# A linear-attention and spiking-FFN block on one core: another sequence on every engine, other lags and PSUM banks

**Trace summary.** How to read it: one execution, slowest core, us unless ns; L and a number is a source line. 1 busy time by engine, 2 the same in 40 slices (tenths; PEclk the granted TensorE clock), 3 DMA queues, 4 the chain that set the end, 5 groups by cost and what they waited for, 6 DMA issues and landing times.

```text
span 268.3 us, 7495 instructions
## 1 busy us (share of the span) xinstructions
PE 226.6 (84%) x2504; PEld 164.9 (61%) x2504; DVE 196.5 (73%) x589; ACT 178.7 (67%) x361; POOL 140.3 (52%) x402
## 2 busy tenths in 40 slices
PE   2245687979999999999999999999999989897730
PEld 0223445557777777777777777777777757575630
DVE  0323557586898989898989888888898887956621
ACT  2222356578787878787878797878787867674330
POOL 3101222244353848484848484848484747574654
PEclk9995559799999999999999999999999999999975
DMA  7103313213130313131423231322222130000010
GB/s 224 46 21 116 104 52 93 68 33 110 31 108 23 119 52 110 54 106 41 119 63 98 67 94 42 118 74 87 77 83 83 59 100 23 1 22 20 2 39 20
DMA packets 24165, 18.81 MB, mean 70 GB/s; under 512 B 3136, under 2 KB 23744, under 8 KB 24128
## 3 DMA queue, kind: packets, MB, share of 16 engines
q1 hardware_dynamic: 23696, 17.12, 21.1%
q10 hardware_dynamic: 432, 1.22, 1.5%
HBM read 12.03 MB, written 6.29 MB: 68 GB/s over the span
## 4 chain that ended last, share of the span: by engine, by line
PE 78%; DVE 7%; ACT 4%; issue 4%; DMA 3%; POOL 2%; POOLq 0%; SPq 0%; ACTq 0%
PE wide L862 11%; PE wide L850 11%; PE wide L655 8%; PE wide L680 6%; PE wide L797 6%; PE wide L774 6%; PE wide L730 4%; PE wide L760 3%; PE wide L670 3%; PE wide L830 3%; DMA xin<-in_x_dram 3%; PE wide L645 3%; PE wide L737 2%; PE wide L810 2%; DVE nmax_q L955 2%
## 5 line engine op out<-in xcount | busy, mean ns | idle before, releaser
L955 DVE TENSOR_REDUCE nmax_k<-wide 128x16 f32<-128x1024 f32 x32 | 39.2, 1224 | 14.5 <-PE wide L680 14.4
L386 POOL TENSOR_SCALAR var<-mv 128x2 f32<-128x2 f32 x64 | 15.6, 243 | 55.2 <-DVE mv L938 52.4
L955 DVE TENSOR_REDUCE nmax_q<-wide 128x16 f32<-128x1024 f32 x32 | 38.9, 1216 | 0.4 <-PE wide L680 0.4
L388 POOL TENSOR_TENSOR rstd<-var,neg_half 128x2 f32<-128x2 f32 x48 | 34.3, 714 | 4.0
L862 PE MATMUL wide<-cst,hsq 128*128 128x128 f32 x256 | 33.3, 284 | 2.2 <-ACT hsq L592 2.2
L541 ACT ACTIVATE eq_t<-wide 128x1024 f32<-128x1024 f32 x32 | 32.6, 1020 | 2.9 <-PE wide L737 2.9
L549 ACT ACTIVATE ek<-wide 128x1024 f32<-128x1024 f32 x32 | 32.9, 1028 | 2.4 <-PE wide L760 2.3
L862 PEld LDWEIGHTS wide<-cst,hsq 128*128 128x128 f32 x256 | 30.1, 193 | 4.4 <-ACT hsq L592 2.8
L850 PE MATMUL wide<-x_t,wfc_t 128*128 128x256 f32 x128 | 31.1, 386 | 0.6 <-ACT x_t L580 0.6
L427 POOL CAST parts_k<-nmax_k 128x16 bf16<-128x16 f32 x32 | 6.3, 197 | 45.8 <-DVE nmax_k L955 45.8
L1033 DVE SCALAR_TENSOR_TENSOR cnt<-y_sb,cnt 128x256 f32<-128x256 f32 x64 | 28.0, 437 | 2.2
(11 more groups left out here) (103 smaller groups left out, 489.9 us busy)
## 6 DMA issues: line engine op xcount, KB each, us to landing
stack<-parts_dram SPq DMA_DIRECT2D x128, 64.0 KB, 2.3
xin<-in_x_dram SPq DMA_DIRECT2D x16, 128.0 KB, 2.5
parts_dram<-hi SPq DMA_DIRECT2D x16, 128.0 KB, 1.8
parts_dram<-lo SPq DMA_DIRECT2D x16, 128.0 KB, 1.9
out_dram<-xo SPq DMA_DIRECT2D x16, 128.0 KB, 1.9
cst<-in_rest_dram ACTq DMA_DIRECT2D x1, 768.0 KB, 5.9
cst<-in_front_dram SPq DMA_DIRECT2D x1, 321.0 KB, 4.4
ind<-in_indicator_dram ACTq DMA_DIRECT2D x1, 256.0 KB, 6.4
```

Source lines behind the costliest of these rows:

```text
L388: pool.tensor_tensor(rstd[k][p][:, :], var[k][:, :], exponent[:, :], ALU.pow).then_inc(s_rstd[k], 1)
L955: dve.tensor_reduce(nm[:, t, :], w.rearrange("p (h m) -> p h m", h=H), AX_X, ALU.max, negate=True).then_inc(s_done[t], 1)
```

**Timings so far.**

| | before |
|---|---|
| time, median of 3 runs | 268.64 us (268.45 to 270.34) |
| the profiled execution's own time, and its span | 270.14 us, 268.3 us |
| busy: PE, PEld | 226.6 us (84%), 164.9 us (61%) |
| busy: DVE, ACT, POOL | 196.5 us (73%), 178.7 us (67%), 140.3 us (52%) |
| chain of waits that ended last, by engine | PE 78%, DVE 7%, ACT 4%, issue 4%, DMA 3%, POOL 2% |
| HBM read, written | 12.03 MB, 6.29 MB |

**Computes.**

```python
h = layernorm(x)
q, k, v = split_heads(h @ qkv_w.T + qkv_b)              # 16 heads of 8
def features(a):                                       # FAVOR+: 64 random features per head
    dn = a / sqrt(8)
    comb = einsum("bhnd,md->bhnm", dn, projection_matrix) - 0.5 * sum(dn * dn)
    comb = comb - max(comb, axis=-1)
    return exp(comb) / sqrt(64) + 1e-6
qp, kp = features(q), features(k)
kv = einsum("bhnm,bhnv->bhmv", kp, v)
out = einsum("bhnm,bhmv->bhnv", qp, kv) / (einsum("bhnm,bhm->bhn", qp, sum_n(kp)) + 1e-6)
x = x + layernorm(merge_heads(out) @ proj_w.T + proj_b)
y = square(relu(x @ W_fc.T)) @ W_proj.T                  # 128 -> 512 -> 128
# five steps: mem = 0.9 * mem + y - (mem > 1); spike = mem > 1
x = x + layernorm(sum(spikes) / 5)
```

**Patch.** The same operations are issued in another sequence on TensorE, ScalarE, VectorE, GpSimd and in the DMA queue. Several change their lag: the q, k products move from t-1 to t, the q features from t-2 to t-1, the output's transposes and projection and the first FFN product one step nearer to their batch. The loop has 23 steps in place of 25. The PSUM banks are given out anew, and the waits that protect them with them. TensorE's list has 9 changes of tile shape per step in place of 14.

```diff
 XT = (4, 4)
-QK = (1, 1)
-V = (2, 2)
-FQ0 = (2, 2)
-FQ1 = (2, 2)
-PQT = (0, 0)
-FT0 = (6, 6)
+QK = (4, 4)
+V = (5, 5)
+FQ0 = (4, 4)
+FQ1 = (6, 6)
+PQT = (1, 1)
+FT0 = (4, 4)
 FT1 = (6, 6)
-FK0 = (0, 0)
-FK1 = (6, 6)
-PKT0 = (3, 3)
-PKT1 = (2, 0)
-KV = (5, 5)
-KVT = (5, 5)
-OUT = (4, 4)
-TROUT = (5, 5)
-ATT = (4, 4)
-PROJ = (4, 4)
-X1T = (3, 3)
+FK0 = (6, 6)
+FK1 = (2, 2)
+PKT0 = (0, 0)
+PKT1 = (0, 0)
+KV = (1, 1)
+KVT = (1, 1)
+OUT = (1, 1)
+TROUT = (1, 1)
+ATT = (0, 0)
+PROJ = (0, 0)
+X1T = (0, 0)
 FF1 = (2, 2)
...
-        STEPS = NB + 9
+        STEPS = NB + 7
...
             for t in range(STEPS):
-                store_lo(t - 2)
-                store_out(t - 9)
                 load_x(t)
                 stack_hi(t - 2)
                 stack_lo(t - 2)
+                store_out(t - 7)
                 store_hi(t - 1)
+                store_lo(t - 1)
...
                 pool.wait_ge(s_mv[k], 2 * (b + 1))
+                wait(pool, s_rstd[k], b)
...
             for t in range(STEPS):
+                rstd_x(t)
                 rstd_spikes(t - 7)
                 output(t - 7)
-                rstd_x(t)
+                rstd_proj(t - 4)
                 inverse_var_x1(t - 5)
-                rstd_proj(t - 4)
+                split_k(t - 2, 1)
                 split_k(t - 2, 0)
-                split_k(t - 2, 1)
                 split_q(t - 2)
...
             for t in range(STEPS):
+                exp_q(t - 4, 0)
+                exp_q(t - 4, 1)
+                copy_kv(t - 4)
                 copy_x_t(t - 1)
                 if t == 1:
                     other_weights()
-                exp_k(t - 3, 0)
-                scale_y(t - 6)
+                square(t - 6)
+                copy_v(t - 2)
                 add_kv_sum(t - 4)
-                copy_parts_k(t - 3, 1)
                 copy_x1_t(t - 5)
                 high_parts(t - 1)
+                copy_parts_k(t - 3, 1)
+                scale_y(t - 6)
+                copy_parts_k(t - 3, 0)
                 exp_k(t - 3, 1)
+                copy_att_t(t - 4)
+                exp_k(t - 3, 0)
                 copy_parts_q(t - 3)
                 rectify(t - 5)
-                copy_att_t(t - 4)
-                square(t - 5)
-                exp_q(t - 3, 1)
-                copy_v(t - 1)
-                copy_kv(t - 3)
                 scale_x(t)
-                exp_q(t - 3, 0)
...
             def x_transposes(b):
...
-                wait(pe, s_xnt, upto(b))
-                wait(pe, s_x1, 2 * upto(b - 3))
+                wait(pe, s_lo, 2 * upto(b))
+                wait(pe, s_maxq[0], upto(b - 1))
+                wait(pe, s_expq[0], upto(b - 2))
...
             def qk_products(b):
...
-                wait(pe, s_lo, 2 * upto(b))
-                wait(pe, s_expk[0], upto(b - 1))
+                wait(pe, s_xnt, upto(b + 1))
...
             def v_products(b):
...
-                wait(pe, s_vsb, upto(b))
-                wait(pe, s_maxq[1], upto(b - 1))
-                wait(pe, s_ptk_sb[1], upto(b - 1))
-                wait(pe, s_relu, upto(b - 3))
+                wait(pe, s_maxq[0], upto(b))
+                wait(pe, s_expq[0], upto(b - 1))
...
             def q_features(b, t):
                 if t == 0:
-                    wait(pe, s_vsb, upto(b + 2))
-                    wait(pe, s_maxq[1], upto(b))
-                    wait(pe, s_relu, upto(b - 2))
+                    wait(pe, s_lo, 2 * upto(b + 2))
+                    wait(pe, s_vsb, upto(b + 1))
+                    wait(pe, s_expq[0], upto(b - 1))
+                    wait(pe, s_ysb, 2 * upto(b - 3))
                 else:
-                    wait(pe, s_maxq[0], upto(b + 1))
-                    wait(pe, s_ptk_sb[0], upto(b + 1))
+                    wait(pe, s_expk[0], upto(b))
...
             def k_features(b, t):
                 if t == 0:
-                    wait(pe, s_lo, 2 * upto(b + 2))
-                    wait(pe, s_expk[0], upto(b))
-                    wait(pe, s_ptq_sb, upto(b))
+                    wait(pe, s_maxq[1], upto(b + 1))
+                    wait(pe, s_expq[1], upto(b))
                 else:
-                    wait(pe, s_expq[0], upto(b))
+                    wait(pe, s_expk[1], upto(b))
+                    wait(pe, s_relu, upto(b - 2))
...
             def q_parts_transposes(b):
...
-                wait(pe, s_expk[0], upto(b + 1))
-                wait(pe, s_ptk_sb[1], upto(b + 1))
+                wait(pe, s_att, upto(b))
...
             def q_features_t(b, half):
...
                 if half == 0:
-                    wait(pe, s_expq[1], upto(b + 1))
+                    wait(pe, s_maxq[0], upto(b + 2))
+                    wait(pe, s_expq[0], upto(b))
+                    wait(pe, s_ysb, 2 * upto(b - 2))
                 else:
-                    wait(pe, s_expk[1], upto(b + 1))
+                    wait(pe, s_maxq[1], upto(b + 2))
+                    wait(pe, s_expk[0], upto(b + 1))
...
             def k_parts_transpose(b, t):
...
                 if t == 0:
-                    wait(pe, s_maxq[0], upto(b + 1))
+                    wait(pe, s_ptk_sb[1], upto(b + 1))
                 else:
-                    wait(pe, s_expk[0], upto(b + 1))
-                    wait(pe, s_maxq[1], upto(b + 1))
+                    wait(pe, s_ptk_sb[0], upto(b))
+                    wait(pe, s_x1t_sb, upto(b - 1))
...
             def kv_product(b):
...
-                wait(pe, s_att, upto(b))
+                wait(pe, s_ptq_sb, upto(b + 1))
...
             def out_product(b):
...
-                wait(pe, s_xnt, upto(b + 4))
-                wait(pe, s_x1, 2 * upto(b))
+                wait(pe, s_kvb, upto(b + 1))
...
             def out_transposes(b):
...
-                wait(pe, s_kvb, upto(b + 1))
-                wait(pe, s_ysb, 2 * upto(b - 1))
+                wait(pe, s_outt, 2 * upto(b + 1))
...
             def att_transposes(b):
...
-                wait(pe, s_outt, 2 * upto(b + 1))
+                wait(pe, s_ptk_sb[0], upto(b + 2))
+                wait(pe, s_x1t_sb, upto(b))
...
             def x1_transposes(b):
...
-                wait(pe, s_maxq[1], upto(b + 3))
-                wait(pe, s_relu, upto(b))
+                wait(pe, s_x1, 2 * upto(b + 1))
...
             def ffn_in(b):
...
-                wait(pe, s_maxq[1], upto(b + 3))
-                wait(pe, s_ptk_sb[1], upto(b + 3))
-                wait(pe, s_x1t_sb, upto(b + 1))
+                wait(pe, s_expk[1], upto(b + 3))
...
             def ffn_out(b):
...
-                wait(pe, s_kvb, upto(b + 3))
-                wait(pe, s_att, upto(b + 2))
+                wait(pe, s_vsb, upto(b + 5))
+                wait(pe, s_expq[0], upto(b + 3))
...
-                qk_products(t - 1)
-                if t == 1:
+                q_features_t(t - 3, 0)
+                kv_product(t - 3)
+                k_features(t - 2, 1)
+                q_features_t(t - 3, 1)
+                v_products(t - 1)
+                kv_transposes(t - 3)
+                x1_transposes(t - 4)
+                x_transposes(t)
+                k_features(t - 2, 0)
+                out_product(t - 3)
+                qk_products(t)
+                if t == 0:
                     other_weights()
-                k_parts_transpose(t - 3, 1)
-                x1_transposes(t - 5)
-                out_transposes(t - 4)
-                k_subtraction(t - 3, 1)
-                q_parts_transposes(t - 3)
-                ffn_in(t - 5)
-                att_transposes(t - 4)
-                kv_product(t - 3)
-                q_features_t(t - 3, 1)
-                projection(t - 4)
-                v_products(t - 1)
-                k_features(t - 2, 0)
-                kv_transposes(t - 3)
-                q_features_t(t - 3, 0)
-                q_features(t - 2, 0)
                 ffn_out(t - 5)
+                k_parts_transpose(t - 2, 1)
+                out_transposes(t - 3)
                 k_parts_transpose(t - 2, 0)
-                k_features(t - 2, 1)
-                x_transposes(t)
+                k_subtraction(t - 2, 1)
                 k_subtraction(t - 2, 0)
-                q_features(t - 2, 1)
-                out_product(t - 3)
+                q_features(t - 1, 0)
+                att_transposes(t - 3)
+                q_parts_transposes(t - 2)
+                ffn_in(t - 4)
+                projection(t - 3)
+                q_features(t - 1, 1)
 
         @block.vector
         def _(dve):
...
                 stats(3, b, [cnt[b % 2][0][:, t * D:(t + 1) * D] for t in range(NT)])
 
             for t in range(STEPS):
-                residual(t - 5)
-                max_k(t - 3, 1)
-                max_q(t - 3, 1)
-                count_spikes(t - 6)
-                divide(t - 4)
+                max_k(t - 3, 0)
+                stats_x(t)
+                if t == 0:
+                    stacked_projection()
+                stats_spikes(t - 7)
+                stats_x1(t - 5)
```

(32 more changed lines are left out.)

**Effect.** Slower: a run takes 0.95% more time than it did.

| | before | after |
|---|---|---|
| median time | 268.54 us (266.66 to 270.34, 4 executions) | 270.84 us (269.68 to 271.83, 4 executions) |
| ratio | | 1.0095, 95% interval 1.0056 to 1.0135 |
| the profiled execution's own time, and its span | 270.14 us, 268.3 us | 269.68 us, 267.9 us |
| busy: PE, DVE, ACT | 226.6, 196.5, 178.7 us | 223.9, 200.6, 178.1 us |
| from one pair of kv transposes to the next, mean of the 11 steps from about 68 to about 214 us | 13.25 us | 13.41 us |

The change makes the kernel 0.95% slower, where 2.6% faster was forecast. The two profiled executions are at opposite ends of their sets: the one of before is the slowest of its four, the one of after the fastest. So their spans differ by 0.4 us the other way, and the traces are read for the steps.

What follows compares the result with a forecast made beforehand. TensorE was taken to set the time, busy 59.79 of 60 us. 268.6 less 9.6 for fewer tile-shape changes plus 2.4 for new waits gives about 261.5 us, range 254 to 268; faster by over 1% 0.77.

Steps and rivals of the forecast that it cites:

- The price of a change of tile shape: On TensorE's path, 0.15 us for one change seen, 0.12 us estimated as mean; five fewer give 9.6 us over 16 batches.
- the term for new waits: TensorE waiting for VectorE's maximum before reused q-feature banks and the exponential before v: 0.15 us a step, 2.4 us in all.
- The other side: Stack loaded about 8 us ahead of its reader, VectorE's delays added; 0.9 us a step gives 273 us; slower 0.11.
- Fill and drain: Filling and draining keep about their length: a batch still passes from first transposes to second FFN product in about five steps.

**Why the prediction was wrong.**

It forecast 261.5 us from five changes of tile shape fewer at 0.12 us, less 0.15 us a step of new waits. The kernel took 270.84 us, 0.95% more than before.

**Main cause of the slowdown.** In the new order the stack of split q and k values, which the feature matmuls read, arrives too late. Its eight loads stand in one queue behind the load of x, which waits for a buffer until the residual of five batches before is done. With a sixth x buffer, and nothing else changed, the kernel took 265.3 us, 1.2% less than before and 5.5 us less than the changed kernel; the same buffer in the kernel before did nothing (268.4 us). With x early but the stack held back further than in the changed kernel, it took 273.9 us. So the late stack turns a gain of 1.2% into a loss of 0.95%. It is not the whole miss: 265.3 us is still 3.8 us above the forecast, and for that a second cause is named below.

**The price of a change of tile shape was right.** The trace of before gave 0.15 us for one pair, and 0.12 was taken. With the kv transposes put ahead of a group of k features in the kernel before, which takes away two changes, the three groups around them became 0.24 us shorter, so 0.12 us each. The Trainium skill, "TensorEngine Tiling (Array Packing)", section "Key Properties", says that a change of tiling mode drains TensorE; by that, each one costs, and the trace agrees, with 0.12 us. That swap shortened the step by 0.18 us, but the median time by only 0.4 us, within its scatter, where 15 such steps would give 2.7; this stays unexplained.

**The step that failed is the term for new waits, "0.15 us a step", 2.4 us in all.** It was put down and not worked out from rows. A step without new waits would have taken about 12.65 us, an estimate: 13.25 us before, less five changes at 0.12. The changed kernel's took 13.41 us on average, so the waits are about 0.8 us a step:

- 0.26 us is the stack, the difference to the 13.15 us with six buffers. It falls in some steps only: the eight loads take 3.6 us to issue in some and up to 4.8 in others, and only after long ones does TensorE wait, 0.3 to 0.84 us. Over the 11 steps this is 2.8 us of the 5.5; 1.7 us lie ahead of these steps in the profiled executions, and about 1 us is a difference of the medians that these two executions do not show.
- About 0.5 us, the larger part of a step's waits, is left with the stack in time. The traces put it down to a chain that was there to be seen in the new order: the two halves of the k maxima are transposed into one bank, each copied before the next, then comes an exponential, then the first FFN product in that exponential's banks. It takes 2.42 us beside some 1.9 us of TensorE's own work (the same groups without waits: 0.05, 0.53, 0.15, 0.43, 0.33, 0.27 and 0.12 us). With six buffers, the transposes together and one copy the wait moved from the subtractions to the product and the usual step did not fall (13.20 us, where six buffers alone gave 13.11); with the exponential over half its columns on top, it fell to 12.99 us. So the runs show 0.1 to 0.2 us of the 0.5 as this chain's. That the rest would then be held by a second chain close behind it, the division, the spike counts and the maximum over the q features on VectorE, is read from the last run's trace, where the transposed q features start 0.27 us later behind the group before them, and no run tests it.

The prediction looked for waits at the places where VectorE's maximum and the exponential stand ahead of the transposed q features and of v. The first of them shows up only as the next limit, behind the others.

**The other side was named, but with a small chance: 0.12 for a time within 1% of before, where the measured one just lies, and 0.11 for a slower one.** The prediction gave as the strongest way to a slower kernel that the stack is loaded only about 8 us ahead of its reader, with VectorE's delays on top, and a time of 273 us for a wait of 0.9 us a step. The place is right, and the path is in part: the buffer is free 7.2 us ahead of the reader (121.28 to 128.48 us), and VectorE's delay reaches the stack through the x load that stands ahead of it in the queue, which the prediction did not name. It counted the time for which the buffer is free and left out what stands in it: 1.0 us for the x load, 3.6 to 4.8 us of issue, and 2.1 us or more to landing. The wait itself came to 0.26 us a step and not 0.9.

**Fill and drain.** The prediction had both keep about their length. From the first matmul to the third pair of kv transposes both profiled executions take 62.9 us (5.15 to 68.09, and 4.83 to 67.78), though the granted clock took another course in each, as shown below, so the equal figures do not prove equal work. From the fourteenth pair to the end it is 54.4 us before (213.87 to 268.3) and 52.6 after (215.29 to 267.9): the drain is 1.8 us shorter, a gain that the forecast did not have.

**What stays open.** From before to after, in the profiled executions, the steps lose 1.8 us (11 times 0.16) and the end gives as much back; the medians differ by 2.3 us. The executions without a profile show no steps. That they have more long issues would fit, but is not shown.

**What to carry to other kernels.**

When a new order brings a load's reader closer, follow the queue and not only the buffer: what stands ahead of the load, what that waits for, and the longest issue seen, not the usual one. The traces here suggest that a saving on the busiest engine is worth only what the next chain leaves: for each pair of operations that share a bank, add up the chain on the other engines and hold it against the work between them. And a wait may move rather than go when one link is cut, so judge by the step's length and not by the wait.

**What the runs showed of the hardware that was not expected.**

- The issue of the eight 64 KB stack loads differs from step to step of one steady loop: 3.62 us in five of the changed kernel's 11 steps and 4.45 to 4.83 in the other six; with six buffers between 3.60 and 5.07. What makes the long ones was not tried. The kernel before has long ones too, up to 5.32 us, and waits for none of them.
- TensorE's granted clock was at half (0.50, the 1.2 GHz level) in the fill and came back to 1.00 between 38 and 40 us before, and between 42 and 44 us after the change. In the kernel before it fell to half once more from about 46 to 50 us, in the changed one it did not:
```profile
38.00:40.00 2.00, 1.58 (x20) 0.80 (x20) 0.96 (x3) 1.94 (x5) 0.00 (x0) 0.57 0.08 24
40.00:42.00 2.00, 1.98 (x38) 1.32 (x30) 1.39 (x9) 0.99 (x3) 0.94 (x2) 1.00 0.48 160
46.00:48.00 2.00, 1.98 (x26) 0.94 (x22) 1.92 (x2) 1.28 (x2) 0.83 (x4) 0.64 0.49 136
48.00:50.00 2.00, 2.00 (x8) 1.33 (x5) 0.00 (x0) 0.84 (x2) 0.91 (x4) 0.51 0.04 13
```
```profile
40.00:42.00 2.00, 2.00 (x36) 1.38 (x32) 0.83 (x1) 1.03 (x1) 0.00 (x0) 0.50 0.03 8
42.00:44.00 2.00, 2.00 (x27) 1.25 (x20) 1.61 (x6) 0.28 (x1) 0.00 (x0) 0.52 0.00 0
```
The first four rows are of the kernel before, the last two of the changed one; the granted clock is the third figure from the end. In the changed kernel TensorE was busy for 1.25 us between 38 and 40 us, and throughout the four us after that, at the end of which the clock rose. In the kernel before it was busy for 1.02 us between 44 and 46, ahead of the second fall. By the third pair of kv transposes both kernels have had 62.9 us since their first matmul; what each half-clock stretch cost was not taken apart.
